# Stage 2 of a graph kernel: four slot comparisons with a per-partition scalar become one tensor-tensor comparison

## What was changed

The four comparisons of a group, in two pairs at two places of VectorE's slot, become one comparison at the place of the second pair. The pattern is repeated over the four chunks and the four slot numbers of each partition over the 340 elements, both as operands with a step of zero. One signal a group takes the place of two.

```diff
             def spread_wx(t, b, j):
                 if j == 0:
                     ve.wait_ge(wx_terms_ready1, t + 1)
-                    ve.wait_ge(slot_ready1, 2 * t + 2)
+                    ve.wait_ge(slot_ready1, t + 1)
...
-            def slot_one_hots(t, b, chunks):
-
-                for j in chunks:
-                    m = v.tensor_scalar(slot_hot[b][:, j, :], iota_lx[:, :, :].rearrange("p l f -> p (l f)"),
-                                        lo_all[:, bass.ds(t * GC + j, 1)], None, ALU.is_equal)
-                m.then_inc(slot_ready1, 1)
+            def slot_one_hots(t, b):
+
+                v.tensor_tensor(slot_hot[b][:, :, :],
+                                iota_lx[:, :, :].rearrange("p l f -> p (l f)").unsqueeze(1).to_broadcast([P, GC, MW]),
+                                lo_all[:, bass.ds(t * GC, GC)].unsqueeze(2).to_broadcast([P, GC, MW]), ALU.is_equal
+                                ).then_inc(slot_ready1, 1)
...
                 if old:
                     spread_wx(t - 1, 1 - b, 0)
-                if new:
-                    slot_one_hots(t, b, (0, 1))
                 if old:
                     spread_wx(t - 1, 1 - b, 1)
...
                 if old:
                     spread_wx(t - 1, 1 - b, 2)
                 if new:
-                    slot_one_hots(t, b, (2, 3))
+                    slot_one_hots(t, b)
                 if old:
                     spread_wx(t - 1, 1 - b, 3)
```

## What the kernel has to compute

```
def _L1_gnn_ref(u, weights, edge_index):
    row, col = (edge_index[0], edge_index[1])
    diff = u[col] - u[row]
    weighted_diff = weights[:, None] * diff
    return jax.ops.segment_sum(weighted_diff, row, num_segments=u.shape[0])

x = _layernorm(x + _L1_gnn_ref(x, edge_weight, edge_index), axis=-1)
```

## Where the time went without the edit

| | before |
|---|---|
| median of 3 runs | 1490.01 us (1486.11 to 1490.11) |
| the profiled execution's own time | 1480.42 us |
| its span | 1478.6 us |
| TensorE busy | 1117.8 us (76%) |
| VectorE busy | 1040.8 us (70%) |
| GpSimd busy | 952.1 us (64%) |
| ScalarE busy | 825.6 us (56%) |
| comparisons of line 1335 | 416, mean 302 ns, from 893.5 to 1457.3 us |

### One profiled run, no edit

One profiled execution on the slowest core, in us unless ns is written; L12 is line 12 of the kernel. 1 busy time (PEld: TensorE's weight loads), 2 busy tenths in 40 slices (PEclk: granted clock), 3 DMA queues, 4 the chain that ended last, 5 costly groups with the idle time before them and its releaser, 6 DMA issues.

```text
span 1478.6 us, 34342 instructions
## 1 busy us (share of the span) xinstructions
PE 1117.8 (76%) x11241; PEld 679.4 (46%) x11241; DVE 1040.8 (70%) x2640; ACT 825.6 (56%) x1482; POOL 952.1 (64%) x968
## 2 busy tenths in 40 slices
PE   1499842988898888888887006888888888888885
PEld 0133311444444444444443004666666666666663
DVE  9636861777777777777777445777777767776776
ACT  1345531555555555555553006777777777777773
POOL 5000037777777777777777767777777777777772
PEclk9999999999999999999998557999999999999998
DMA  2622034555555555555555111111111111111110
GB/s 60 217 41 34 1 67 93 104 108 107 107 103 103 105 102 103 101 103 101 103 106 120 21 23 13 13 13 13 12 13 13 13 12 13 13 13 12 13 13 15
DMA packets 214121, 86.58 MB, mean 59 GB/s; under 512 B 188357, under 2 KB 204712, under 8 KB 213961
## 3 DMA queue, kind: packets, MB, share of 16 engines
q0 software_dynamic: 36912, 45.90, 17.9%
q1 hardware_dynamic: 176887, 39.90, 13.6%
q10 hardware_dynamic: 290, 0.41, 0.1%
HBM read 67.01 MB, written 19.13 MB: 58 GB/s over the span
## 4 chain that ended last, share of the span: by engine, by line
POOL 38%; PE 24%; issue 20%; DVE 17%; DVEq 1%; DMA 1%; ACT 0%; POOLq 0%
POOL gx L663 29%; PE ps L781 8%; PE ps L771 3%; PE ps L789 3%; DVE yT L1204 3%; DVE sumT L1226 3%; PE ps L698 3%; DVE yr L1210 2%; DVE prod L1215 2%; POOL arena L649 2%; POOL fill_tab L623 2%; POOL arena L644 2%; POOL arena L654 2%; PE ps L765 1%; PE ps L709 1%
## 5 line engine op out<-in xcount | busy, mean ns | idle before, releaser
L856 PE MATMUL ps<-arena 128*128 128x272 bf16 (+2 forms) x3744 | 478.1, 287 | 177.4 <-DVE arena L1326 177.3
L663 POOL DMA_INDIRECT gx<-x_tab,idx_dst x416 | 432.9, 1041 | 139.7 <-issue 132.1
L856 PEld LDWEIGHTS ps<-arena 128*128 128x128 bf16 x3744 | 357.2, 98 | 298.9 <-DVE arena L1326 212.6
L634 POOL DMA_INDIRECT gx<-src_tab,sidx x416 | 397.7, 956 | 145.2 <-issue 107.1
L1326 DVE TENSOR_TENSOR arena<-arena 128x1020 bf16<-128x1020 bf16 x416 | 283.7, 683 | 0.0
L1199 DVE TENSOR_TENSOR z<-ps,xsT 128x512 f32<-128x512 f32 x416 | 275.0, 682 | 10.2 <-issue 6.6
L973 ACT ACTIVATE arena<-iota_k,arena 128x384 bf16<-128x384 f32 x416 | 230.1, 600 | 8.6 <-PE ps L856 8.6
L976 ACT ACTIVATE arena<-arena,ones 128x1536 bf16<-128x1536 bf16 x104 | 163.9, 1576 | 3.4
L623 POOL DMA_INDIRECT fill_tab<-arena,start_u x25 | 25.1, 1002 | 179.5 <-DVE end_u L1151 172.2
L1343 DVE TENSOR_TENSOR arena<-gx,w_all 128x136 f32<-128x136 f32 x104 | 31.2, 300 | 154.4 <-DMA gx<-x_tab,idx_dst 154.4
L765 PE MATMUL ps<-compT,rep 48*128 48x512 bf16 x416 | 130.9, 396 | 0.0
(11 more groups left out here) (243 smaller groups left out, 1395.4 us busy)
## 6 DMA issues: line engine op xcount, KB each, us to landing
types_b<-type_tab SPq DMA_DIRECT2D x104, 86.0 KB
fill_tab<-arena SPq DMA_DIRECT2D x8, 832.0 KB, 10.1
gx<-src_tab,sidx POOLq DMA_INDIRECT x416
fill<-fill_tab SPq DMA_DIRECT2D x104, 64.0 KB, 2.0
scan_tab<-sum_rows SPq DMA_DIRECT2D x104, 64.0 KB
gx<-x_tab,idx_dst POOLq DMA_INDIRECT x416
keep_all<-keep_tab SPq DMA_DIRECT2D x4, 768.0 KB, 15.4
src_tab<-x_sb SPq DMA_DIRECT2D x4, 400.0 KB, 10.5
```

Source lines behind the costliest of these rows:

```text
L634: g.indirect_dma_start(gx[b][:, c % STREAMS, :], None, src_tab, bass.IndirectOffsetOnAxis(sidx[:, c:c + 1], 0)).then_inc(gathered[b], 16)
L663: g.indirect_dma_start(g1[b][:, c % GC, :], None, x1_tab, bass.IndirectOffsetOnAxis(idx_dst[:, c:c + 1], 0)).then_inc(gathered1[b], 16)
L856: m = te.matmul(sums[h], row_hot[b][:, j, h * P:(h + 1) * P], spread[b][:, j, a, 0:cols], start=False, stop=True, skip_group_check=True)
```

## Measured

Run time went up by 6.4%.

The kernel became slower: 1583.4 us median of 4 runs (1581.64 to 1584.89) against 1488.7 us for the kernel before, now also the median of 4 runs (1486.11 to 1490.11), a ratio of 1.0638 with a 95% interval of 1.0615 to 1.066. The profiled execution has a span of 1580.2 us, 101.6 us more than before.

A forecast was written before the change was run, and what follows sets the result against it. GpSimd's gathers were taken to bound stage 2, with VectorE's added 0.5 to 0.6 us a group covered by idle time. Shorter gathers would save 42 us at most, counted as some 35 us, giving 1455 us, range 1444 to 1478.

The forecast's parts named there:

- What bounds stage 2: Stage 2, 104 groups of four chunks: GpSimd's four gathers set the pace, 5.5 us a group; VectorE idles 1.5 us.
- The length of the new comparison: VectorE in stage 2: one comparison of 1360 elements with an f32 operand, estimated at 1.54 us.
- Which operation holds up a gather: Stage 2: per-partition-scalar comparisons hold up GpSimd, tensor-tensor forms do not; without them every gather takes 0.94 us.
- the counter-example: Stage 2 gather at 1226.03, with an f32 product and a bf16 spreading product inside it, taking 0.94 us.
- The gain of 35 us: Stage 2: all gathers at 0.94 us save 416 x 0.1 = 42 us at most, counted as some 35 us.
- The way to the other side: Stage 2: the long comparison holds up GpSimd for its whole 1.5 us, 104 x 1 us more, about 1590 us; slower 0.11.

## Afterwards

### Why the prediction was wrong

It forecast 1455 us, faster, and the kernel took 1583.4 us. **The main cause: the new comparison is one VectorE operation of 1.57 us with both inputs in SBUF, and a GpSimd gather that begins inside such an operation waits for its end.** In 99 of 104 groups one gather met it and took 1.9 us or more, typically 1.99 in place of 0.94 us; the gathers of the stage, which set its pace, were busy for 101.0 us more, and the span grew by 101.6 us. With the slot numbers read from PSUM, the comparison just as long (1558 ns) but with one SBUF input, the kernel took 1492.3 us, where the kernel before took 1484.7 us beside it.

- **What bounds stage 2: right.** The prediction read that GpSimd's gathers pace it and VectorE has slack. With four tensor-tensor comparisons, which occupy VectorE longer still (1.78 us a group), the kernel took 1481.0 us.
- **The length of the new comparison: right.** It was worked out as 1.54 us, and measured 1.57.
- **Which operation holds up a gather: wrong, and this is the step that failed.** The prediction said that the comparisons with a per-partition scalar hold up GpSimd and the tensor-tensor forms do not, because a pair of comparisons fell into a gather of 1.32 us. It looked at what lies *inside* the long gather. What counts is what runs when the gather *begins*: that gather began at 1223.15 inside a spreading product (VectorE's product of the comparisons' result and the terms, a tensor-tensor operation of 0.68 us), which had begun at 1222.98 and ended at 1223.66, and the gather ended 0.81 us after that. That pair of comparisons came too late to matter. The first half of the sentence holds in a small way: a gather that begins inside a comparison with a scalar waits for its end, but of 0.30 us little is left. Over the stage the gathers that began in these comparisons waited 2.8 us, and those that began in spreading products 36.6 us. The gather of 0.94 us that was taken as the counter-example began at 1226.03, and the first VectorE operation inside it at 1226.21, so nothing was running when it began.
- **The gain of 35 us: did not come.** It hung on the same step: all of the gathers' waits, 42 us at most, were put down to the comparisons, whose share is at most 2.8 us. The waits of 1.25 to 1.4 us belong to the spreading products, and they stayed at 36.6 us after the change. With four scalar comparisons at the new place and one signal a group, too, about one gather in four still took over 1.1 us, and the kernel took 1481.8 us.
- **The way to the other side:** about 1590 us was named for the case that the long comparison holds up GpSimd, with a chance of 0.11 for slower. That the size came close is partly luck, as two errors cancel: it had a gather wait for the whole 1.5 us in place of an old wait of 0.4 us, but the gather begins 0.4 us into the comparison and waits 1.05 us, and the old wait stays, since it was never the comparisons'. The chance was low for a kernel whose trace already had a gather waiting for a tensor-tensor operation.

The Trainium skill states the mechanism, on the page "SBUF — State Buffer", section "Who interferes with whom": a VectorE instruction with two SBUF inputs contends with a GpSimd instruction that reads SBUF, since its second input comes through a read interface that both share. By the section "Summary: rules for kernel authors" of that page, whichever of the two issues second is blocked until the first is done. The traces agree for gathers that come second: they read their indices from an SBUF tile, those that began 0.4 us into a comparison with two SBUF inputs took 1.99 us, and those that began at the same point of a comparison with one input in PSUM took 0.94 us. The other direction does not show: in the kernel before, a spreading product that began 0.41 us after a gather of 0.94 us did took 0.69 us, as elsewhere, and the longest of the stage after the change took 0.74 us.

### What to carry to other kernels

Where GpSimd's gathers set the pace, the length of a single VectorE operation with two SBUF inputs is a cost of its own, whatever slack VectorE has: merging four short operations into one long one can lengthen the wait of each gather that meets it. Here four tensor-tensor comparisons (1481.0 us) or four with a per-partition scalar (1481.8 us) gave all of the time back, and one long comparison with an input in PSUM nearly all (1492.3 us), against 1484.7 us for the kernel before. The scalar form has no proven merit of its own, as the four short operations without it did as well. To find who holds an operation up, line up the *end* of the delayed one with the end of what was running when it *began*, and look for a constant distance; overlap alone misleads.

### What the runs showed of the hardware that was not expected

- In stage 2 a delayed gather nearly always ends 0.81 to 0.82 us after the operation that held it, whether that lasted 1.57 us (the comparison) or 0.68 us (a spreading product). An undisturbed gather takes 0.94 us. After a scan of stage 1 it is 0.75 us. So a gather that begins with no more than about 0.94 - 0.82 = 0.12 us of an operation left loses nothing.
- A comparison with a per-partition scalar holds a gather as well: in the kernel before, gathers that began with 0.15 to 0.22 us of one left took 0.97 to 1.04 us and ended 0.81 to 0.82 us after it. Whether that comes from the column of scalars or from something else in this form, no run here tells. The 33 gathers that began in the first 0.07 us of a comparison's record took the plain 0.94 to 0.95 us.
- At the boundary between two operations the gather gets its turn even if VectorE's next operation, with two SBUF inputs as well, follows at once: the gather of 1228.12 after the change ended 0.82 us after the end of the product at 1228.69, while the records show the next operation starting at 1228.61 and another at 1228.82. It is not quite without exception: before the change four gathers ended 1.4 to 1.6 us after the operation in which they began, held by a later one.
- The waits lock into a rhythm. The release of one gather sets when the next begins, and so the fourth of each group began 0.39 to 0.40 us into the comparison in nearly every group.
